# Earlier statistics of token tile 7, finer waits on the GpSimd sums, and moved rounds in a sublayer pair on eight cores

### What does this kernel compute?

```python
x = x + attention(layernorm(x), Wq, Wk, Wv, Wo)      # blocks of 64 and 16 global tokens, causal
h = layernorm(x)
gate = silu(act_quant(h) @ weight_quant(w_gate).T)   # weights rounded to -1, 0, 1 times a scale
up = act_quant(h) @ weight_quant(w_up).T             # rows of h rounded to 8 bits
return x + act_quant(gate * up) @ weight_quant(w_down).T
# x: (4, 4096, 1024) f32; wq, wk, wv, wo: 1024 x 1024; inner size 4096
```

### Which lines change?

In the prologue VectorE calls `x_stats(7)` between `x_evac(4)` and `x_evac(5)`, no longer after `x_evac(5)`. GpSimd's sums of `x` are split into `x_sum2` and `x_sum4`, put in another order, and TensorE's second product waits for six of the eight, its sixth for all. In the first output pass VectorE takes the row sums and row maxima ahead of the evicting additions. The first gate step waits for single evictions of the last output pass, not for all. The sums of the down weights are issued four per step, each waiting for two of the four loads. Near the end the sums of part 2 have a buffer of their own (`ssc`) and move from step 25 to step 18, the rounds of the first eight hidden chunks are spread anew over steps 25 and 26, their transposes are issued ahead of the next load, and one load of `x1` moves behind them.

```diff
@@ -71,7 +71,7 @@
-D_AT = (0, 3, 6, 9, 12, 16, 19, 22, 26, 29, 32)
+D_PART = (0, 1, 3, 4)
@@ -192,6 +192,7 @@
         wdt = at("wdt", [128, 52 * KB], F8, o_xw)
+        ssc = at("ssc", [128, 1536], F16, o_wb0 + 28 * KB)
         ssb = [at("ssb%d" % k, [128, 512], F16, off)
@@ -425,7 +426,9 @@
             k = ("S1", "S2", "S4").index(name)
-            return ssb[k][:, 0:512] if p % 2 else ss0[:, k * 512:(k + 1) * 512]
+            if p % 2:
+                return ssb[k][:, 0:512]
+            return (ssc if p == 2 else ss0)[:, k * 512:(k + 1) * 512]
@@ -668,7 +671,7 @@
                         e.wait_ge(ot_st[1], 16 * 12)
-                        for k in range(4):
+                        for k in (KO[0], KO[2], KO[1], KO[3]):
                             e.dma_start(wd[k][:, 0:8192],
@@ -704,9 +707,10 @@
                     more = chunk(m)[2] != 3 and load_no(m) + 3 < 48
-                    if more and j >= 2:
+                    back = h_prev(p)
+                    ahead = j >= 2 and back is not None
+                    if more and ahead:
                         hin_load(load_no(m) + 3)
-                    back = h_prev(p)
                     if p == 5:
@@ -715,7 +719,7 @@
                         transpose=True).then_inc(ht_ld[j], 16)
-                    if more and j < 2:
+                    if more and not ahead:
                         hin_load(load_no(m) + 3)
@@ -725,9 +729,10 @@
                     hin_load(no)
-                x1r_load(0)
                 for m in range(8):
                     h_transpose(m)
+                e.wait_ge(pUw, 7 * 27)
+                x1r_load(0)
                 for d in range(8):
@@ -807,7 +812,7 @@
                         if g % 12 == 0:
-                            t.wait_ge(xs_g, 8 * tt + 8)
+                            t.wait_ge(xs_g, 8 * tt + 6)
                             t.wait_ge(xt_a, 8 * tt + 8)
@@ -828,6 +833,8 @@
                         t.wait_ge(ev_d, 5 * g + 2)
+                        if g % 12 == 0:
+                            t.wait_ge(xs_g, 8 * tt + 8)
                     else:
@@ -1130,7 +1137,7 @@
                                 if s == 0:
-                                    t.wait_ge(o_d, 6 * NP)
+                                    t.wait_ge(o_d, 6 * 7 + (2 if gate else 1))
                                 elif gate:
@@ -1148,6 +1155,8 @@
                                     t.wait_ge(sr_d, 3 * p - 1)
+                                if s == 0:
+                                    t.wait_ge(o_d, 6 * 7 + (5 if gate else 6))
                                 if s and gate:
@@ -1353,8 +1362,8 @@
                 x_evac(4)
+                x_stats(7)
                 x_evac(5)
-                x_stats(7)
                 x_norm(7)
@@ -1597,16 +1606,16 @@
                                             ALU.subtract).then_inc(wt_d, 1)
-                        if s:
-                            o_evac(i, s - 1)
-                        elif i:
-                            o_evac(i - 1, 6)
                         if i == 0:
...
                                 row_max(28 + s)
-                        elif s < 6:
+                        if s:
+                            o_evac(i, s - 1)
+                        elif i:
+                            o_evac(i - 1, 6)
+                        if i and s < 6:
                             ln2(2 * (i - 1) + s // 3, s % 3)
@@ -1627,7 +1636,7 @@
                     s1, s2, s4 = [again(p, k) for k in ("S1", "S2", "S4")]
-                    v.wait_ge(pUw, 7 * (16 if p == 1 else 23 + p))
+                    v.wait_ge(pUw, 7 * (14 + 2 * p if p < 3 else 23 + p))
                     v.tensor_tensor(s2, a22, s3, ALU.subtract).then_inc(sr_d, 1)
@@ -1683,7 +1692,6 @@
                     if s == 26:
-                        h_round(3)
                         h_round(4)
@@ -1707,8 +1715,6 @@
                         h_scale(0)
-                    if s == 26:
-                        h_round(5)
                     if s >= 27:
@@ -1740,13 +1746,14 @@
                         h_round(0)
+                        h_round(1)
                     if s == 26:
-                        h_round(6)
+                        h_round(5)
                     if s == 31:
...
                         again_sums(1)
-                    if s == 25:
+                    if s == 18:
                         again_sums(2)
@@ -1755,9 +1762,9 @@
                     if s == 25:
-                        h_round(1)
+                        h_round(2)
                     if s == 26:
-                        h_round(7)
+                        h_round(6)
                     if s == 31:
@@ -1830,11 +1837,12 @@
                 step(25)
-                h_round(2)
+                h_round(3)
                 for d in range(8):
...
                         if d == 0:
+                            h_round(7)
                             h_sum3(0)
@@ -2094,26 +2102,28 @@
                     if s == 0:
-                        a.wait_ge(o_d, 6 * NP)
+                        a.wait_ge(o_d, 6 * 7 + 1)
                     else:
...
                         a.wait_ge(ud_d, 4 * (s - 1) + 2)
+                    else:
+                        a.wait_ge(o_d, 6 * 7 + 3)
+                        a.wait_ge(oa_g, 3 * 7 + 2)
                     snap(1, pb[UX[x]])
...
                         l2(15)
-                    if s == 26:
-                        y_round(3)
-                        y_round(4)
-                    if s >= 8 and s != 26:
+                    if s >= 8:
                         a.wait_ge(gd_d, 3 * s + 1)
...
                         a.wait_ge(gd_d, 3 * s)
+                    else:
+                        a.wait_ge(oa_g, 3 * 8)
                     snap(2, pb[GX[x]])
@@ -2122,7 +2132,7 @@
                     snap(3, pb[UX[x]])
-                    if s < 8 or s == 26:
+                    if s < 8:
                         a.wait_ge(gd_d, 3 * s + 1)
@@ -2137,7 +2147,6 @@
                         y_round(5)
-                        y_round(6)
                     if s == 31:
@@ -2145,7 +2154,7 @@
                     if s == 26:
-                        y_round(7)
+                        y_round(6)
                     if s == 31:
@@ -2156,6 +2165,10 @@
                         y_round(2)
+                        y_round(3)
+                        y_round(4)
+                    if s == 26:
+                        y_round(7)
                     if s == 31:
@@ -2234,20 +2247,34 @@
-                def x_sums(j):
+                def x_sum2(j):
                     tt, jj = j // 8, j % 8
...
                     p_.wait_ge(xt_d, 12 * tt + 2 * (jj - 3))
+                    if tt:
+                        p_.wait_ge(pP, 7 * 11 + 6)
+                    p_.tensor_tensor(xw_tok(S2, tok), xw_tok(S1, tok),
+                                     xw_tok(A11, tok), ALU.subtract).then_inc(xs_g, 1)
+
+                def x_sum4(j, done):
+                    tt, jj = j // 8, j % 8
+                    tok = (jj % 4) * 128
                     if tt == 0:
                         p_.wait_ge(xh_a, jj - 3)
-                    if tt:
-                        p_.wait_ge(pP, 7 * 11 + 6)
-                    k = 8 * tt + 2 * (jj - 4)
-                    p_.tensor_tensor(xw_tok(S2, tok), xw_tok(S1, tok),
-                                     xw_tok(A11, tok), ALU.subtract).then_inc(xs_g, 1)
-                    p_.wait_ge(xs_g, k + 1)
+                    p_.wait_ge(xs_g, 8 * tt + done)
                     p_.tensor_tensor(xw_tok(S4, tok), xw_tok(A12, tok),
                                      xw_tok(S2, tok), ALU.subtract).then_inc(xs_g, 1)
+
+                def x_sums(j):
+
+                    x_sum2(j)
+                    x_sum4(j, 1)
+                    x_sum2(j + 1)
+                    x_sum4(j + 1, 3)
+                    x_sum2(j + 2)
+                    x_sum2(j + 3)
+                    x_sum4(j + 2, 5)
+                    x_sum4(j + 3, 6)
@@ -2296,15 +2323,13 @@
                 w_sums(0)
-                for j in range(4, 8):
-                    x_sums(j)
+                x_sums(4)
                 for g in range(NG):
...
                     if g == 12:
-                        for j in range(12, 16):
-                            x_sums(j)
+                        x_sums(12)
                     if kind == "Q":
@@ -2392,8 +2417,8 @@
                                          ALU.subtract).then_inc(wo_g, 1)
+                        normalise(30)
                         o_adds(0, 0)
-                        normalise(30)
                         normalise(31)
@@ -2427,8 +2452,8 @@
                     if k % 4 == 0:
-                        for j in range(4):
-                            p_.wait_ge(fd_ld[j], 16)
+                        p_.wait_ge(fd_ld[KO[0 if g < 4 else 1]], 16)
+                        p_.wait_ge(fd_ld[KO[2 if g < 4 else 3]], 16)
                         p_.wait_ge(pUw, 7 * (16 + g if g >= 2 else 16))
```

(9 more changed lines are left out.)

### Where does the old version spend its time?

The page is one execution under the profiler, slowest core; times in us unless marked ns, Lnnn a source line. Parts: engine busy times, 40 slices in busy tenths (PEclk is TensorE's granted clock), DMA queues, the critical chain, the costliest instruction groups (busy, mean ns, idle before and its releaser), DMA issues.

```text
span 1574.8 us, 24534 instructions; the slowest of 8 cores (1568.4 to 1574.8 us)
## 1 busy us (share of the span) xinstructions
PE 1520.2 (97%) x7266; PEld 710.6 (45%) x7266; DVE 836.0 (53%) x1417; ACT 678.9 (43%) x1037; POOL 693.1 (44%) x560
## 2 busy tenths in 40 slices
PE   4999999999999999999899999999999987999999
PEld 3445454544545445454444444444444433444444
DVE  7123232445545353443467767765565576666663
ACT  3335444344434334342244433544545454454541
POOL 4213232321533232332547783768988863222221
PEclk9999999999999999999999999999999998999999
DMA  9775758467385767678379965223242248888894
GB/s 293 193 211 139 216 165 239 153 184 251 93 229 171 197 186 197 191 185 254 121 224 287 300 204 174 88 96 140 94 183 86 85 145 164 213 205 207 215 242 131
DMA packets 162913, 289.32 MB, mean 184 GB/s; under 512 B 93136, under 2 KB 105680, under 8 KB 157664
## 3 DMA queue, kind: packets, MB, share of 16 engines
q1 hardware_dynamic: 153344, 241.21, 53.7%
q0 software_dynamic: 9120, 46.14, 9.8%
q10 hardware_dynamic: 320, 0.41, 0.1%
HBM read 201.73 MB, written 62.91 MB: 168 GB/s over the span
## 4 chain that ended last, share of the span: by engine, by line
PE 86%; DMA 4%; DVE 4%; issue 2%; DVEq 1%; ACT 1%; POOL 1%; SPq 0%; ACTq 0%; POOLq 0%
PE pb L789 36%; PE pb L1104 23%; PE pb L1221 12%; PE pb L1042 8%; PE pb L901 2%; DMA ot<-wd 2%; PE pb L882 2%; PE pb L863 1%; DMA wo<-wo 1%; PE pb L929 1%; DVEq L1241 1%; PE pb L942 1%; DMA xin<-x 0%; PE pb L854 0%; DMA hr<-hq 0%
## 5 line engine op out<-in xcount | busy, mean ns | idle before, releaser
L789 PE MATMUL pb<-xw,wb 128*128 128x512 f32 x1344 | 613.3, 599 | 4.6 <-POOL xw L2249 4.0
L789 PEld LDWEIGHTS pb<-xw,wb 128*128 128x128 f32 x1344 | 242.5, 190 | 256.9 <-issue 253.2
L2423 POOL TENSOR_TENSOR hst<-hst,sil 128x512 f32<-128x512 f32 x96 | 125.9, 1311 | 188.7 <-ACT sil L2072 185.9
L1042 PE MATMUL pb<-wo,cx 128*128 128x512 f32 x448 | 197.2, 596 | 1.3 <-ACT e L2035 1.0
L2069 ACT COPY eb<-pb 128x512 f32<-128x512 f32 x192 | 109.3, 583 | 122.4 <-PE pb L1104 106.5
L1042 PEld LDWEIGHTS pb<-wo,cx 128*128 128x128 f32 x448 | 83.9, 191 | 102.8 <-issue 102.1
L2019 ACT ACTIVATE to<-tr,cf 128x1024 fp8e4<-128x1024 f32 x72 | 82.7, 1148 | 102.8 <-DVE tr L1473 102.5
L1674 DVE TENSOR_REDUCE sc<-hst 128x1 f32<-128x512 f32 x128 | 87.0, 681 | 69.0 <-POOL hst L2423 65.6
L2072 ACT ACTIVATE sil<-sil,sc 128x512 f32<-128x512 f32 x96 | 69.3, 722 | 122.8 <-DVE sil L1769 85.7
L2012 ACT ACTIVATE tr<-tr 128x1024 f32<-128x1024 f32 x96 | 100.6, 1050 | 22.6 <-DMA tr<-wg 10.7
L2226 POOL TENSOR_TENSOR wb<-wb 128x512 f32<-128x512 f32 x24 | 32.0, 1335 | 120.5 <-DMA wb<-wk 61.0
(11 more groups left out here) (217 smaller groups left out, 2374.2 us busy)
## 6 DMA issues: line engine op xcount, KB each, us to landing
tr<-wg SPq DMA_DIRECT2D x64, 512.0 KB, 6.0
tr<-wu SPq DMA_DIRECT2D x64, 512.0 KB, 5.2
h_scr<-hst SPq DMA_DIRECT2D x48, 512.0 KB, 2.6
hin<-h_scr SPq DMA_DIRECT2D x48, 512.0 KB, 5.0
tr<-wd SPq DMA_DIRECT2D x40, 512.0 KB, 5.2
ot<-wd SPq DMA_DIRECT2D x24, 512.0 KB, 6.7
wb<-wk POOLq DMA_DIRECT2D x8, 1024.0 KB, 10.6
ctx_scr<-ct POOLq DMA_DIRECT2D x32, 256.0 KB, 4.7
```

The lines of the kernel that those rows point to most:

```text
L789: mi = t.matmul(pb[BANK[bank]][:, 0:512], wt_[:, off:off + 128], xw[:, a_slot * 2048 + kc * 512: a_slot * 2048 + (kc + 1) * 512], start=fi ...
L1042: mi = t.matmul(pb[BANK[bank]][:, 0:512], cx[i % 2][:, off:off + 128], wo7[:, w0:w0 + 512], start=(kc == 0 and s in (0, 1, 3, 4)), stop=(k ...
L2423: p_.tensor_tensor(ap, ap, sil[k][:, 0:512], ALU.mult).then_inc(hm_g, 1)
```

### How fast was the old version?

| What | Before |
|---|---|
| median of the timed runs | 1582.33 us |
| range of the timed runs | 1580.24 to 1658.73 us |
| the profiled execution's own time | 1576.71 us |
| span of its slowest core | 1574.8 us |
| spans of all cores | 1568.4 to 1574.8 us |
| TensorE matmul busy | 1520.2 us (97%) |
| VectorE busy | 836.0 us (53%) |
| ScalarE busy | 678.9 us (43%) |
| GpSimd busy | 693.1 us (44%) |
| DMA, mean rate over the span | 184 GB/s |

### What happened to the run time?

Change in run time: -0.74%.

The changed kernel takes 1569.57 us (median of 12 runs) against 1581.82 us for the kernel before (12 runs). The ratio is 0.9926, with a 95% interval of 0.9907 to 0.9945: about 11.7 us less (1581.82 x 0.0074), clear of noise and under 2%.

What follows compares the result with a forecast made beforehand. TensorE is busy for 1520.2 of 1574.8 us, so only its waits can shrink; savings in five places sum to about 11 to 12 us, discounted a little, giving 1572 us, range 1563 to 1582 us.

Steps and rivals of the forecast that it cites:

- What bounds the kernel: Whole kernel: TensorE is busy for 1520.2 of 1574.8 us, so the change can touch only its waits.
- The prologue: Start of the kernel: 3.5 of 5.6 us won from TensorE's waits for tile 7 and GpSimd's sums of x.
- Group 12: At group 12: the split of GpSimd's sums of x takes most of a 1.3 us wait.
- The first output pass: First output pass: 1.5 us won of 2.9 us spent behind a row maximum that now precedes the eviction.
- The first gate step: First gate step: its finer waits give about 1 us.
- The seam to the down products: Before the down product: 4.1 and 2.1 us waits go, hs2a's stays or grows one or two; 4 to 5 us won.
- The way to the other side: Later eighth round and crowded step 25 lengthen the seam 8 to 10 us against 6 won elsewhere; about 1585 us.

### Why was the prediction right, and where it was not?

The time forecast was 1572 us, in a range of 1563 to 1582 us; 1569.57 us were measured against 1581.82 us before, a ratio of 0.9926 (0.9907 to 0.9945). The direction, the size and "within 2%" were right, and so was the reason, that TensorE waits less while its work stays the same. The terms of the sum were not all right: one was far too large, two too small, and a loss was left out, and that the total came so near is in part luck: the errors cancelled.

**What bounds the kernel: right.** TensorE is busy for 97% of the span before, and the change adds or removes no product. The main cause of the gain is that TensorE waits less for VectorE and GpSimd in three places, the prologue, the first output pass and the last steps before the down products, and that its clock dips less behind them. Between the profiled executions the first output product comes 3.0 us earlier, the output stage is 3.6 us and the gate and up stage 5.4 us shorter, and the down stage 1.6 us longer, 10.4 us in all (medians of undisturbed cores). Of the parts undone alone the first output pass weighs most: with its old order put back the output stage took 214.4 us instead of 209.0 us, and the ratio to the kernel before was 0.9966 (0.9942 to 0.9990, from two executions) instead of 0.9926.

**The prologue: size right, split not as assumed.** 3.5 us were forecast, as part of a 2.9 us wait for token tile 7 and a 2.7 us wait for GpSimd's sums of x. The stretch up to the transposes of the global tokens in the first group became 3.7 us shorter (47.4 to 43.6 us), and 3.0 us of it were left at the first output product. The earlier statistics of tile 7 are what it can't do without: with them alone put back the stretch took 47.0 us, with the split of GpSimd's sums undone as well 46.6 us. The forecast had treated the two waits as two savings. It also left out the clock: with the statistics put back all eight cores had a stretch of 5 us between 30 and 40 us at a granted clock of 0.66 to 0.78, and in the changed kernel one undisturbed core of six had.

**Group 12: too large.** About 1.3 us were forecast from the same split at group 12, and 0.4 us came. The 1.3 us wait for GpSimd's sums is gone, but right behind it TensorE waits 2.3 us instead of 1.2 us for GpSimd's normalised scores. From the global tokens to the first output product, cores without a dip of the clock or a longer wait took 696.0 us before and 695.6 or 695.7 us after; with the whole prologue and the split undone they took 696.0 to 696.2 us again, with the statistics of tile 7 alone undone 695.6 to 695.8 us.

**The first output pass: the wrong wait, and too small.** 1.5 us were forecast, from a 2.9 us wait for the row maximum. That wait did not shrink: it was 0.6 to 2.9 us over the cores before (median 0.9) and 0.6 to 2.4 us after (median 1.4), and the 2.9 us were those of one core. What the new order removes is TensorE's 3.1 us wait for the normalised scores, on all eight cores, two steps further along: row sum on VectorE, normalisation on GpSimd, transposes on TensorE. With it goes most of the loss by the clock, which with the old order put back fell to 0.56 to 0.75 for 5 us on seven of eight cores. The order is worth 4 to 5 us; the stage itself became 3.6 us shorter from before to after, and putting the old order back cost 5.4 us, a difference within the scatter of this stage, whose median was 208.7 to 211.1 us in kernels that differ only elsewhere.

**The first gate step: right.** About 1 us was forecast from its finer waits. TensorE reached the fifth gate step 51.5 us after the first gate product instead of 52.6 us, the same on every core: its 1.3 us wait for the last output eviction is gone, and one of 0.4 us for ScalarE is new.

**The seam to the down products: right in kind, too small.** 4 to 5 us net were forecast, with waits of 4.1 and 2.1 us gone and the last wait, for the block sums hs2a, longer by one or two. From gate step 21 (steps count from 0) to the first down product TensorE took 75.6 us instead of 83.2 us, and the down stage was 1.6 us longer: 6.0 us net. Both waits are gone. The last one grew from 5.6 to 7.5 us because the eighth round stands behind step 26: with the old division of the rounds the down stage was 1.7 us shorter. The low clock behind it, of which a part was counted as won, stayed: 0.50 for 5 us. What the forecast did not name is GpSimd. It gets in VectorE's way: operations of VectorE that take 0.16 to 0.21 us took 1.16 to 1.81 us while a GpSimd operation of 1.3 to 2.0 us ran. Each of the waits came back with a part undone. With the down-weight sums back in steps 25 and 26 TensorE waited 1.6 us again, and the stretch from step 21 took 77.6 us; with the sums of part 2 back in step 25 it waited 1.1 us, and the stretch took 76.6 us; with both it waited 1.6 and 2.9 us, and the stretch took 80.9 us. With the old division of the rounds it waited 2.5 us, and the stretch took 78.5 us. These two effects, of both kinds of sums and of the rounds, 5.3 and 2.9 us, make 8.2 us, against 7.6 us measured; all three together were not undone in one kernel, and since two of them don't simply add, neither need the third.

**A loss that the forecast put at nothing.** The sums of part 2 move from step 25 to step 18, and the forecast has no term for what they cost there. Steps 17 to 20 took 53.1 us instead of 50.1 us, since in step 18 the three sums run beside GpSimd and take 4.2 us (0.41, 1.53 and 2.22 us) instead of 1.3 us: TensorE waits 2.0 us, and on three of six cores the clock dips. With that move alone undone the four steps took 50.1 us again, and the gate and up stage 337.9 us instead of 339.8 us. For the whole kernel this is not resolved: the ratio was 0.9902 (0.9875 to 0.9930) against 0.9926 (0.9907 to 0.9945).

**The way to the other side.** A seam longer by 8 to 10 us, for 1585 us in all, did not come about: step 25 took on more rounds without a new wait over 0.9 us.

### What carries over to other kernels?

- Follow a helper engine's late operation to the last wait it causes on the busy engine, not only the first one: the row sum cost 3.1 us on every core through GpSimd's normalisation, and the clock fell behind it, while the wait for the row maximum before it did not shrink.
- Read a wait on several cores before pricing it: the one of 2.9 us for the row maximum was 0.6 us on three other cores of the same execution.
- Before small VectorE operations are called cheap, look at what GpSimd runs beside them. Moving GpSimd's work out of a crowded step helped; moving VectorE's sums into a step where GpSimd was busy made them three times as long.
- When several waits at one seam are removed together, undo them one at a time and in pairs, and cut the stage so that a gain and a loss in it don't hide each other: two changes that cost 2.0 and 1.1 us alone cost 5.3 us together, and over the whole stage this looked like 2.4 us, as the second of them won 3.0 us a few steps earlier.

### What did the runs show of the hardware that was not expected?

- In these rows a VectorE operation on two SBUF operands, or on one and a scalar, waits out the GpSimd operation in progress, small or large: 128x2 numbers took 1.78 us instead of 0.16 us, 128x512 in f16 took 2.22 us instead of 0.42 us. A reciprocal in the same stretch took 0.17 us.
- In these rows the granted clock falls after TensorE has stood still, and stays low past the stall: after the 7.5 us wait for hs2a it was 0.50 from 1305 to 1310 us, while TensorE was at work again from 1306.18 us. Whether a wait of 2 to 3.5 us brings a dip differs from core to core in the same execution.
